# One test for each pair of tiles in the expert loops, in place of one for each round of four

## The chip, the cores and the metric

The kernel runs on one core of one Trainium2 chip. What is measured is the device time of one whole execution in microseconds; the number shown for a kernel is the median of its runs. All arithmetic is in 32 bit floats.

## The reference

A vision tower of four blocks works on 1024 tokens of 192 numbers. Each block is `h = h + mixer(layernorm(h))` and then `h = h + ffn(layernorm(h))`. The first three feed-forward parts are mixtures of experts, and they are what the change touches:

```python
# block 0 (called m0 in the kernel): 16 experts, three picked for each token, and expert 0 for all
topv, topi = jax.lax.top_k(probs, K_ROUTE)                  # K_ROUTE = 3
h = layernorm(gelu(xf @ fc1_w[e] + fc1_b[e])) * ln_w[e] + ln_b[e];  y = h @ fc2_w[e] + fc2_b[e]
# block 1 (m1): 16 experts, two picked, 192 -> 768 -> 192
h = gelu(x @ W1e + b1e);  y = y + ge * (h @ W2e + b2e)
# block 2 (m2): 32 experts, two picked, 192 -> 512 -> 512 -> 64 -> 192
h = gelu(xt @ W1[e] + b1[e]);  h = gelu(h @ W2[e] + b2[e]);  z = h @ W3[e] + b3[e];  out = z @ Wl[e] + bl[e]
```

The fourth block is a state-space mixer and a feed-forward part of splines. The reference computes all experts for all tokens and weighs them; only the picked ones count.

Run on its inputs, the reference's three routers pick each expert so often that, when each expert's tokens are cut into tiles of 128, m0 needs 32 tiles, m1 21 and m2 36.

## The kernel before

Each mixture of experts has three stages. `route_stage` (L881) picks the experts on VectorE, gives every token a slot so that each expert's slots begin at a multiple of 128, and writes into a small integer tensor `expert_of` which expert a tile belongs to; GpSimd scatters the tokens to their slots in HBM (L1043). `expert_loop` (L1177) runs the experts, one tile of 128 slots at a time. `combine_stage` (L1049) gathers the results back.

How many tiles are in use is known only at run time. `m.tiles` is the most there can be (40 for m0, 32 for m1, 48 for m2); the last element of `expert_of` holds the number of rounds of U = 4 tiles that are in use. Each of the five engines reads it into a register at the start of the loop stage (`value_load`, L1143) and runs the same schedule, `pipelined` (L1135).

The schedule goes by turns. A turn takes in one pair of tiles at the first step and works on the pairs before it at the later ones: a step with lag 1 works on the pair of the turn before, a step with lag 2 on the pair before that. A round is two turns. The first two rounds are written out without a condition. Then a loop runs over the rounds 2 to `m.tiles // U` (L1155): if the round is in use (L1156) it does both turns; if it was the last one in use (L1159) it does the LAG = 2 closing turns that empty the pipeline, and GpSimd waits for all stores (`all_stored`, L1255). The two conditions are also looked at in the rounds that are not in use.

The steps of m1 on TensorE in each turn, in this order: `layer1` of the pair before (L1282 and L1287, 48 matmuls), `turn_x` of the new pair (L1211, L1212, transposes), `layer2` of the pair before that (L1328, 24 matmuls). ScalarE does the gelu after layer 1 (L1336). For m2 the order is `layer2` (L1382, 64 matmuls), `layer1` (L1282, L1287), `turn_x`, and `layer34` (L1392, L1398), whose last matmuls wait for VectorE (L1419) in the middle.

SyncE's queue issues all loads of a turn in a fixed order: the two token tiles (`load_x`, L1198), then for each of the two tiles the weights of layer 1 (`load_w`, L872; in m1 and m2 these are two arrays, the second called `late`), then the last layers' weights of the pair before. Before each weight load it reads the expert of the tile from `expert_of` (L868). A weight load waits until the tile that used the buffer one round earlier is done with it. GpSimd stores the results (L1239).

Of the kernel before, what the change touches and what calls it, by code (L numbers as in the profile page):

```python
# [12 lines left out]
I32 = mybir.dt.int32  # L13
U32 = mybir.dt.uint32
ALU = mybir.AluOpType
ACT = mybir.ActivationFunctionType
AX_X = mybir.AxisListType.X
# [16 lines left out]
C_IOTA = C_LT + P  # L34
# [846 lines left out]
def route_stage(nc, T, m, weights, meanwhile=None):  # L881
# [6 lines left out]
    E, K, C, name = m.E, m.K, m.C, m.name  # L888
    with ExitStack() as ctx:
        sb = lambda n, s, dt=F32: ctx.enter_context(nc.sbuf_tensor(f"{name}r_{n}", s, dt))  # L890
# [13 lines left out]
        ends = sb("ends", [P, E])  # L904
# [3 lines left out]
        slot_of = sb("slot_of", [P, C, NT, E])  # L908
        slot_f = sb("slot_f", [P, C, NT])
        past = sb("past", [1, m.tiles, E])  # L910
        map_f = sb("map_f", [1, m.tiles + 1])
        round_used = sb("round_used", [1, m.tiles // U])
        s_c, s_sh, s_e, s_tk, s_rk, s_sl, s_map = sems(
            nc, ctx, f"{name}r", "chain", "shifted", "exps", "taken", "ranks", "slots", "experts")
        iota = T.consts[:, C_IOTA:C_IOTA + E]
# [2 lines left out]
        with nc.Block() as block:  # L918
# [27 lines left out]
            def _(dve):  # L946
                chain = Chain(dve, s_c)
# [29 lines left out]
                for k in range(2, C):  # L977
# [32 lines left out]
                chain(dve.tensor_reduce(map_f[:, 0:m.tiles], past[:, :, :], AX_X, ALU.add))  # L1010
                chain(dve.tensor_scalar(map_f[:, 0:m.tiles], map_f[:, 0:m.tiles], float(E - 1), None, ALU.min))

                chain(dve.tensor_scalar(round_used[:, :], T.consts[0:1, C_IOTA:C_IOTA + m.tiles // U], float(U),
                                        ends[0:1, E - 1:E], ALU.mult, ALU.is_lt))
                chain(dve.tensor_reduce(map_f[:, m.tiles:m.tiles + 1], round_used[:, :], AX_X, ALU.add))
                dve.tensor_copy(m.expert_of[:, :], map_f[:, :]).then_inc(s_map, 1)

                for k in range(K):
# [112 lines left out]
U = 4  # L1131
LAG = 2


def pipelined(eng, m, steps, at_end=None):  # L1135

    rounds, least = m.tiles // U, N_TOK * m.C // (P * U)
    used = eng.value_load(m.expert_of[0:1, m.tiles:m.tiles + 1], min_val=least, max_val=rounds)  # L1143

    def turn(i, q, first_pair=None, last_pair=None):
        for lag, body in steps:
            back, pair = divmod(q - lag, 2)
            if first_pair is not None and q - lag < first_pair or last_pair is not None and q - lag > last_pair:
                continue
            body(eng, Loop(i + back if back else i, isinstance(i, int) and i + back == 0), (2 * pair, 2 * pair + 1))  # L1150

    for i in range(2):
        for q in range(2):
            turn(i, q, first_pair=-2 * i)
    with eng.Fori(2, rounds) as i:  # L1155
        with eng.If(i < used):  # L1156
            for q in range(2):
                turn(i, q)
        with eng.If(i + 1 == used):  # L1159
            for q in range(2, 2 + LAG):  # L1160
                turn(i, q, last_pair=1)
            if at_end:
                at_end(i + 1)


class Loop:
# [10 lines left out]
def expert_loop(nc, T, m, weights, layers, halves=False):  # L1177
# [6 lines left out]
    with ExitStack() as ctx:  # L1184
        sb = lambda n, s, dt=F32: ctx.enter_context(nc.sbuf_tensor(f"{name}e_{n}", s, dt))
# [59 lines left out]
        with nc.Block() as block:  # L1245
# [6 lines left out]

            @block.gpsimd
            def _(pool):
                def all_stored(rounds):  # L1255
                    for u in range(U):
                        pool.wait_ge(s_out[u], rounds * 16)
                pipelined(pool, m, steps["pool"], all_stored)

            @block.tensor  # L1260
# [1021 lines left out]
def tower(nc, a, out):  # L2282

    with ExitStack() as ctx, ExitStack() as early, ExitStack() as soon:
# [30 lines left out]
        for m in (T.m0, T.m1, T.m2):  # L2315

            m.s_scattered, = sems(nc, ctx, m.name, "scattered")
            m.s_gathered = sems(nc, ctx, m.name, *[f"gathered{t}" for t in range(NT)])
            m.s_stored = sems(nc, ctx, m.name, *[f"stored{u}" for u in range(U)])
            if m.biased:  # L2320
                m.gates = sb(f"{m.name}_gates", [P, NT, m.E])
            m.gate = sb(f"{m.name}_gate", [P, m.C, NT])
            m.slots = sb(f"{m.name}_slots", [P, m.C, NT], U32)
            m.expert_of = sb(f"{m.name}_expert_of", [1, m.tiles + 1], I32)
        for name in WEIGHTS:
            if name.startswith(DONE_BEFORE_MIXER):
                T.w[name] = soon.enter_context(nc.sbuf_tensor(name, list(a[name].shape), F32))
# [183 lines left out]
```

## Time and profile before

| | |
|---|---|
| median of 3 runs | 1534.06 us (1533.27 to 1535.3) |
| the profiled execution | 1534.45 us, its span 1532.7 us |
| TensorE busy | 1215.7 us, 79% of the span |
| loop of m0, on TensorE | 136 to 249 us |
| loop of m1, on TensorE | 411 to 526 us |
| loop of m2, on TensorE | 697 to 957 us |
| last stage (splines) | from about 1230 us to the end |

The span is the time from the first instruction to the last; the time of the execution holds 1.75 us more. In the rows below, PE is TensorE's matmuls and PEld its weight loads, DVE is VectorE, ACT ScalarE, POOL GpSimd and SP SyncE; a name with a q (SPq, PEldq) is that engine's sequencer or DMA issue, which is not counted as busy. L1159 is line 1159 of the kernel.

### The profile page before, as it was taken

The page shows a single profiled execution, that of the slowest core. Times are in us where ns is not written, and L with a number is a line of the kernel's source. Part 1 is how long each engine was busy: PE and PEld are TensorE (multiplying, and loading weights), DVE is VectorE, ACT ScalarE, POOL GpSimd, SP SyncE. Part 2 cuts the span into 40 slices and gives each one's busy share as a digit, 9 for nine tenths or more (in the row PEclk, how much of TensorE's full clock was granted, in tenths as well). Part 3 has the DMA queues.
Part 4 walks back from the last instruction along what each step waited for, and adds up shares of the span by engine and source line. Part 5 has one row for each costly group of instructions (what it writes and reads, how often), then busy time and mean ns, then how long its engine had stood idle before and what let it go on. Part 6 is the DMA issues. An engine that isn't in the chain of part 4 may idle for free. (4 is left out here: it accounts for less than half of the span.)

```text
span 1532.7 us, 22989 instructions
## 1 busy us (share of the span) xinstructions
PE 1215.7 (79%) x7352; PEld 940.2 (61%) x7352; DVE 653.2 (43%) x1682; ACT 447.2 (29%) x1059; POOL 276.0 (18%) x363
## 2 busy tenths in 40 slices
PE   6856996396299858807899999097688899999998
PEld 5634664175199726707899898034466344479998
DVE  3452553555011145431111111459243734669990
ACT  1323442042033214202223332033232423245430
POOL 1133333522311142240000000531211000000000
PEclk8866997587599957658999999588589899999999
DMA  7632883100579520044767774103100222212121
GB/s 244 217 112 86 252 252 94 47 2 4 178 247 301 180 72 1 1 172 156 262 236 250 260 268 160 46 13 52 21 1 3 112 78 83 75 62 83 62 83 42
DMA packets 86458, 186.65 MB, mean 122 GB/s; under 512 B 17895, under 2 KB 50251, under 8 KB 80110
## 3 DMA queue, kind: packets, MB, share of 16 engines
q1 hardware_dynamic: 76158, 164.04, 33.8%
q0 software_dynamic: 9792, 20.07, 4.0%
q10 hardware_dynamic: 432, 1.57, 0.3%
q8 instruction: 42, 0.69, 0.2%
q14 instruction: 34, 0.28, 0.1%
HBM read 159.25 MB, written 26.39 MB: 121 GB/s over the span
## 5 line engine op out<-in xcount | busy, mean ns | idle before, releaser
L2252 PE MATMUL ps<-kan_basis,kan_w 128*128 128x512 f32 x384 | 166.9, 598 | 8.9 <-DVE kan_basis L2232 8.9
L2260 PEld LDWEIGHTS ps<-kan_w,kan_basis 128*128 128x128 f32 x1024 | 166.4, 190 | 1.0 <-issue 1.0
L2260 PE MATMUL ps<-kan_w,kan_basis 128*128 128x192 f32 x1024 | 166.8, 326 | 0.3 <-PE ps L2260 0.3
L1382 PE MATMUL ps<-m_h,m2e_w 128*128 128x128 f32 x1152 | 134.1, 278 | 8.3 <-issue 7.6
L2232 DVE SCALAR_TENSOR_TENSOR kan_basis<-kan_knot,kan_spline 128x1024 f32<-128x1024 f32 (+1 forms) x112 | 107.0, 993 | 76.2 <-PE ps L2252 72.0
L1382 PEld LDWEIGHTS ps<-m_h,m2e_w 128*128 128x128 f32 x1152 | 132.2, 194 | 10.6 <-issue 9.6
L2252 PEld LDWEIGHTS ps<-kan_basis,kan_w 128*128 128x128 f32 x384 | 73.7, 192 | 101.7 <-issue 101.7
L1223 DVE COPY m2e_xsT<-ps 128x128 f32<-128x128 f32 x36 | 10.2, 283 | 180.9 <-PE ps L1212 180.9
L1412 ACT ACTIVATE m_h<-ps,m2e_w 128x128 f32<-128x128 f32 x144 | 41.1, 368 | 140.8 <-PE ps L1382 140.8
L236 PE MATMUL ps<-consts,xn 128*96 128x128 f32 x96 | 27.9, 397 | 59.3 <-DVE xn L200 59.3
L1043 POOL DMA_INDIRECT slots_x_out<-xn,m_slots x56 | 56.4, 1006 | 79.5 <-DVE m_slots L1004 63.3
L2169 ACT ACTIVATE kan_near<-kan_dist 128x1024 f32<-128x1024 f32 (+1 forms) x28 | 24.5, 875 | 141.0 <-DVE kan_dist L2203 141.0
L1239 POOL DMA_DIRECT2D slots_y_out<-m2e_y x36 | 19.5, 542 | 252.9 <-DVE m2e_y L1234 249.8
L215 POOL TENSOR_TENSOR n_rstd<-n_var,power 128x1 f32<-128x1 f32 x64 | 37.4, 587 | 145.3 <-DVE n_var L187 145.0
L1336 ACT ACTIVATE m_h<-ps,m1e_w 128x128 f32<-128x128 f32 x144 | 38.4, 398 | 72.6 <-PE ps L1287 72.6
L236 PEld LDWEIGHTS ps<-consts,xn 128*96 128x96 f32 x96 | 12.6, 180 | 71.3 <-DVE xn L200 68.3
L269 ACT ACTIVATE x<-ps 96x256 f32<-96x256 f32 x48 | 18.2, 379 | 120.4 <-PE ps L236 120.3
L1405 ACT ACTIVATE m_h<-ps,m2e_w 128x128 f32<-128x128 f32 x144 | 39.1, 382 | 37.7 <-PE ps L1287 37.7
L1328 PE MATMUL ps<-m1e_w,m_h 128*128 128x192 f32 x288 | 48.8, 327 | 0.0
L1577 ACT ACTIVATE m_hT<-ps,m0e_w 128x128 f32<-128x128 f32 x96 | 35.2, 461 | 46.2 <-PE ps L1552 46.2
L1328 PEld LDWEIGHTS ps<-m1e_w,m_h 128*128 128x128 f32 x288 | 46.5, 190 | 0.2
L1223 DVE COPY m1e_xsT<-ps 128x128 f32<-128x128 f32 x24 | 6.8, 283 | 82.5 <-PE ps L1212 82.5
(462 smaller groups left out, 2303.4 us busy)
## 6 DMA issues: line engine op xcount, KB each, us to landing
m2e_w<-in_e_w SPq DMA_DIRECT2D x36, 1154.0 KB, 7.7
m1e_w<-in_e_w SPq DMA_DIRECT2D x24, 576.0 KB, 5.5
kan_w<-in_kan_w SPq DMA_DIRECT2D x12, 1024.0 KB, 4.8
kan_w<-in_kan_w SPq DMA_DIRECT2D x16, 768.0 KB, 4.1
m0e_w<-in_e_w SPq DMA_DIRECT2D x32, 336.0 KB, 3.8
m0e_w<-in_e_w SPq DMA_DIRECT2D x32, 291.0 KB, 3.5
m1e_w<-in_e_w SPq DMA_DIRECT2D x24, 387.0 KB, 5.0
m2e_w<-in_e_w SPq DMA_DIRECT2D x36, 258.0 KB, 2.8
```

Source lines behind the costliest of these rows:

```text
L215: pool.tensor_tensor(self.rstd[:, t:t + 1], self.var[:, t:t + 1], power, ALU.pow).then_inc(self.s_rstd, 1)
L236: mm = pe.transpose(T.ps[0:DC, bank, col + c * P:col + (c + 1) * P], src[:, t, c * DC:(c + 1) * DC], T.ident)
L1043: pool.indirect_dma_start(T.slots_x, bass.IndirectOffsetOnAxis(m.slots[:, k, t:t + 1], 0), T.xn[:, t, :], None).then_inc(m.s_scattered, 16)
L1328: mm = pe.matmul(out, h1[:, u, j * P:(j + 1) * P], w2[:, u, j * D:(j + 1) * D], start=(j == 0), stop=(j == FC - 1))
L1336: act.activation(h1[:, u, j * P:(j + 1) * P], layer1_out(u, j), ACT.Gelu, bias=w1[:, u, F + j:F + j + 1]).then_inc(s_g, 1)
L1382: mm = pe.matmul(out, w23[:, u, k * F + j * P:k * F + (j + 1) * P], h1[:, u, k * P:(k + 1) * P], start=(k == 0), stop=(k == FC - 1))
L1405: act.activation(h1[:, u, j * P:(j + 1) * P], layer1_out(u, j), ACT.Gelu, bias=w1[:, u, F + j:F + j + 1]).then_inc(s_g1, 1)
L1412: act.activation(h2[:, u, j * P:(j + 1) * P], T.ps[:, 4 * (u % 2) + 2, j * P:(j + 1) * P], ACT.Gelu, bias=w23[:, u, B2 + j:B2 + j + 1]).th ...
L1577: act.activation(hT[:, u, j * P:(j + 1) * P], T.ps[:, 4 * (u % 2) + 2, j * P:(j + 1) * P], ACT.Identity, bias=w2[:, u, LNB + j:LNB + j + 1 ...
L2232: dve.scalar_tensor_tensor(basis[:, b % RING, 0:n], knot[:, u, 0:n], ROUND + k, spline[:, u, 0:n], ALU.is_equal, ALU.mult).then_inc(s_basi ...
L2252: mm = pe.matmul(T.ps[:, 4 * half + j, :], w[:, i % WRING, k * HID + j * P:k * HID + (j + 1) * P], basis[:, b % RING, 0:HALF], start=start ...
L2260: mm = pe.matmul(T.ps[:, 4 * half + t, 0:D], basis[:, b % RING, c * HALF + t * P:c * HALF + (t + 1) * P], w[:, i % WRING, (2 * k + c) * D: ...
```

## The change

The router writes two numbers in place of one: how many rounds have their first pair of tiles in use, and how many have their second. Every engine reads both. In the loop each turn stands under its own condition, and after each turn stands its own copy of the closing turns, so that the loop may end after the first pair of a round.

```diff
-        map_f = sb("map_f", [1, m.tiles + 1])
-        round_used = sb("round_used", [1, m.tiles // U])
+        map_f = sb("map_f", [1, m.tiles + 2])
+        round_used = sb("round_used", [1, 2, m.tiles // U])
...
-                chain(dve.tensor_scalar(round_used[:, :], T.consts[0:1, C_IOTA:C_IOTA + m.tiles // U], float(U),
-                                        ends[0:1, E - 1:E], ALU.mult, ALU.is_lt))
-                chain(dve.tensor_reduce(map_f[:, m.tiles:m.tiles + 1], round_used[:, :], AX_X, ALU.add))
+                for pair in range(2):
+                    chain(dve.tensor_scalar(round_used[:, pair, :],
+                                            T.consts[0:1, C_IOTA + 2 * pair:C_IOTA + 2 * pair + m.tiles:U], 1.0,
+                                            ends[0:1, E - 1:E], ALU.mult, ALU.is_lt))
+                chain(dve.tensor_reduce(map_f[:, m.tiles:m.tiles + 2], round_used[:, :, :], AX_X, ALU.add))
...
-    used = eng.value_load(m.expert_of[0:1, m.tiles:m.tiles + 1], min_val=least, max_val=rounds)
+    with_first, with_second = [eng.value_load(m.expert_of[0:1, m.tiles + pair:m.tiles + pair + 1], min_val=least,
+                                              max_val=rounds) for pair in range(2)]
...
     with eng.Fori(2, rounds) as i:
-        with eng.If(i < used):
-            for q in range(2):
-                turn(i, q)
-        with eng.If(i + 1 == used):
-            for q in range(2, 2 + LAG):
-                turn(i, q, last_pair=1)
-            if at_end:
-                at_end(i + 1)
+        with eng.If(i < with_first):
+            turn(i, 0)
+            with eng.If(i == with_second):
+                for q in range(1, 1 + LAG):
+                    turn(i, q, last_pair=0)
+                if at_end:
+                    at_end(i + 1, i)
+        with eng.If(i < with_second):
+            turn(i, 1)
+            with eng.If(i + 1 == with_first):
+                for q in range(2, 2 + LAG):
+                    turn(i, q, last_pair=1)
+                if at_end:
+                    at_end(i + 1, i + 1)
...
-                def all_stored(rounds):
+                def all_stored(first_pairs, second_pairs):
                     for u in range(U):
-                        pool.wait_ge(s_out[u], rounds * 16)
+                        pool.wait_ge(s_out[u], (first_pairs if u < 2 else second_pairs) * 16)
```

## Rows read from the trace of the kernel before

**Rows 1.** The page, engines: busy us (share of the span) xinstructions

```profile
PE 1215.7 (79%) x7352; PEld 940.2 (61%) x7352; DVE 653.2 (43%) x1682; ACT 447.2 (29%) x1059; POOL 276.0 (18%) x363
```

**Rows 2.** Busy time by stretch, PE: stretch, us, busy (x), PEclk, DMA share, GB/s

```profile
408.00:527.00 119.00, 109.80 (x912) 0.95 0.75 238
694.00:960.00 266.00, 250.38 (x2160) 0.97 0.67 225
...
764.70:773.60 8.90, 8.90 (x64) 0.80 0.75 285
```

**Rows 3.** The page, DMA issues: xcount, KB each, us to landing

```profile
m2e_w<-in_e_w SPq DMA_DIRECT2D x36, 1154.0 KB, 7.7
m1e_w<-in_e_w SPq DMA_DIRECT2D x24, 576.0 KB, 5.5
...
m0e_w<-in_e_w SPq DMA_DIRECT2D x32, 336.0 KB, 3.8
```

**Rows 4.** PE in order of time, end of the m1 loop: start, us, what [idle before]

```profile
495.43 2.94 PE L1282 MATMUL ps<-m1e_xsT,m1e_w 128*128 128x128 f32 x24 [0.85 <-DMA m1e_w<-in_e_late]
...
504.23 2.84 PE L1282 MATMUL ps<-m1e_xsT,m1e_w 128*128 128x128 f32 x24
...
513.71 2.94 PE L1282 MATMUL ps<-m1e_xsT,m1e_w 128*128 128x128 f32 x24 [0.57 <-DMA m1e_w<-in_e_late]
```

**Rows 5.** SyncE's issues in order of time, m1 loop

```profile
491.49 1.43 SPq L872 DMA_DIRECT2D m1e_w<-in_e_w  x2
494.02 0.94 SPq L1198 DMA_DIRECT2D m1e_x<-slots_x_out  x2
...
500.93 1.53 SPq L872 DMA_DIRECT2D m1e_w<-in_e_w  x2
502.72 0.86 SPq L1198 DMA_DIRECT2D m1e_x<-slots_x_out  x2
```

**Rows 6.** SyncE at L1143: ns min/median/max, first and last start; then its next issue

```profile
L1143 SPq TENSOR_LOAD <-m_expert_of x3: 271/272/275, 133.4 to 694.2; - x3
...
133.99 3.46 SPq L1198 DMA_DIRECT2D m0e_x<-slots_x_out  x6
```

**Rows 7.** TensorE's sequencer at the two conditions: ns min/median/max, first and last start

```profile
L1159 PEldq COMPARE_BRANCH  x24: 75/207/4142, 169.9 to 959.3; - x24
...
L1156 PEldq COMPARE_BRANCH  x24: 77/77/210, 157.2 to 959.0; - x24
```

**Rows 8.** PE in order of time, m2 loop, the first matmuls of six turns

```profile
746.38 7.31 PE L1382 MATMUL ps<-m_h,m2e_w 128*128 128x128 f32 x64
...
764.70 9.11 PE L1382 MATMUL ps<-m_h,m2e_w 128*128 128x128 f32 x64 [4.63 <-issue]
...
780.03 7.31 PE L1382 MATMUL ps<-m_h,m2e_w 128*128 128x128 f32 x64
...
794.30 7.41 PE L1382 MATMUL ps<-m_h,m2e_w 128*128 128x128 f32 x64 [0.58 <-issue]
...
807.93 7.31 PE L1382 MATMUL ps<-m_h,m2e_w 128*128 128x128 f32 x64
...
822.24 7.41 PE L1382 MATMUL ps<-m_h,m2e_w 128*128 128x128 f32 x64 [0.61 <-issue]
```

**Rows 9.** Instruction packets by stretch (packets, MB, share): 761:768, 768:1040, 1420:1524

```profile
q8 instruction: 2, 0.03, 1.7%
...
q14 instruction: 2, 0.02, 0.0%
...
q8 instruction: 6, 0.10, 0.4%
```

**Rows 10.** The page, the costliest groups: one line of the last stage

```profile
L2260 PE MATMUL ps<-kan_w,kan_basis 128*128 128x192 f32 x1024 | 166.8, 326 | 0.3 <-PE ps L2260 0.3
```

**Rows 11.** m0 loop in order of time: one turn's weight issues, and ScalarE two turns later

```profile
216.68 3.89 SPq L872 DMA_DIRECT2D m0e_w<-in_e_w  x4
...
225.85 2.20 ACT L1577 ACTIVATE m_hT<-ps,m0e_w 128x128 f32<-128x128 f32 x6 [2.92 <-PE ps L1552]
```

More of the change, by code:

```diff
@@ L2323, in tower @@
             m.slots = sb(f"{m.name}_slots", [P, m.C, NT], U32)
-            m.expert_of = sb(f"{m.name}_expert_of", [1, m.tiles + 1], I32)
+            m.expert_of = sb(f"{m.name}_expert_of", [1, m.tiles + 2], I32)
         for name in WEIGHTS:
```

## The prediction, made before the changed kernel ran

> **What bounds the kernel now.** The page first: TensorE is busy 79% of the span [rows 1]. Then the stretches of the loops, as only they change: of the 119 us around the m1 loop TensorE is busy 109.8, of the 266 us around m2 250.4 [rows 2]. A turn left out is therefore worth a whole turn of TensorE, and a hole made in its work costs its length. Last the tile counts. The loads show 24 tiles run in m1, 36 in m2 and 32 in m0 [rows 3]; the reference's routers need 21, 36 and 32. So m1 runs three tiles for nothing and can end two tiles earlier; m0 and m2 fill their last round and gain nothing. They only pay.
>
> **The turn saved in m1.** TensorE opens a turn with L1282. The last three start at 495.43, 504.23 and 513.71 [rows 4]. With 11 pairs the closing turns start one turn sooner, so the last layer 1 starts where the one before it does now: 513.71 - 504.23 = 9.5 us saved. What follows (closing layers, last stores, the two unused rounds, the barrier) has the same length.
>
> **Given back in m1.** Two of those starts are preceded by a wait for the `late` weights (0.85 and 0.57 us) [rows 4]: the loads come late there. Why, is in SyncE's row of issues. Inside a round the token loads follow the weight loads after 502.72 - 500.93 - 1.53 = 0.26 us; at the end of a round after 494.02 - 491.49 - 1.43 = 1.10 us [rows 5]. The 0.84 us between them are the end of a round: L1159 taken, the loop's own branch, L1156 not taken. The queue issues almost without a pause here, and so the DMAs queued behind a branch all go out later. The change adds a test that jumps and one that doesn't in the middle of each round: nearest to 0.5 of the 0.84 us (0.1 if only the branches themselves count, 0.84 if it costs as much as a round's end). It is met in rounds 2, 3 and 4 before the last loads: 3 x 0.5 = **+1.5 us** (0.3 to 2.5). On TensorE the same tests lie behind queued matmuls of `layer2`; the end of a round shows no hole there now, so nothing.
>
> **The second number read.** At the start of each loop SyncE reads the count at 133.4 and issues the first token load at 133.99 [rows 6]; TensorE stands idle until that load lands. A second read repeats the 0.58 us. Three loops: 3 x 0.58 = **+1.7 us** (0.8 if the two overlap, 1.8). The other engines read beside it. The one more VectorE operation in the router lies beside the scatter on GpSimd (cover gone, it would cost 0.2 us a router): 0.
>
> **The middle of a round in m2.** Here TensorE's turn ends with matmuls that wait for VectorE in their midst, so its sequencer has nothing queued ahead when it comes to the tests. A turn that begins a round starts 822.24 - 807.93 = 14.31 us after the one before, a turn inside a round 807.93 - 794.30 = 13.63 us [rows 8]: the end of a round costs 0.68 us. It has two branches that jump and one that falls through; a jump takes 207 ns and a fall-through 77 [rows 7]. The new middle has one of each: about half, 0.35 us. In 7 rounds: **+2.5 us** (0 if hidden as in m1, 4.8 at the price of a round's end). The Trainium skill (Advanced Engine Details and Errata, Control Flow Timing) has about 108 ns for a compare-and-branch; by it two of them over 7 rounds would be an estimated 1.5 us, but this trace has 207 ns for the one that jumps.
>
> **The code that must be fetched.** This is the largest price. The first time TensorE jumps over the closing turns in m2, the test at L1159 takes 4142 ns instead of 207 [rows 7], the idle time before 764.70 is 4.63 us and ends with nothing that the profile names ("issue"), and the matmuls after it take 9.11 us instead of 7.31 at a granted clock of 0.80, between the levels of 1.2 and 2.4 GHz [rows 2, 8]. Two instruction packets move just then, and none of that queue in the 272 us after [rows 9]: code is fetched once and then stays. The price: 764.70 - 746.38 - 14.31 = 4.0 us, and in the next turn 780.03 - 764.70 - 13.63 = 1.7 us: 5.7 us. Why here and not in m1 or m0? Size. In the last stage six packets come in 104 us, five intervals, in which 104 / 0.163 = 638 matmuls (166.8 us / 1024 = 0.163 us each [rows 10]) and as many weight loads run: one packet is about 256 of TensorE's instructions. Its closing turns in m2 are 200 matmuls and 200 weight loads with some 23 waits, 1.65 packets; in m1 about 209 instructions, 0.8; in m0 0.4. I take it that a packet is fetched ahead when the one before it is entered, since otherwise straight code too would stall at each packet; then a jump over less than one finds its target there, a jump over 1.65 mostly does not. The change puts a second copy of the closing turns in the middle of the round, and TensorE jumps over it in round 2, before it comes to the old one. Counting TensorE's instructions in the program onto the packets, and setting the count so that it fits the times of the fetches in m1 and m2, the old jump goes from packet 24.5 to 26.2; the new one goes from 24.8 to 26.5 and the old one then from 27.5 to 29.1. Both skip a packet: one more stall, **+5.7 us** (0 if the second jump's target, which is only 0.1 inside its packet, turns out to be fetched, since then the stall has only moved; 8 if the fetch is slower under load). In m1 and m0: 0.
> The Trainium skill (Runtime: NRT & Kernel Launch, Instruction fetch mechanics) says that a taken branch whose target isn't in the current window of two pages of 16 KiB forces a fetch, and also that TensorE's instruction memory holds 128 KiB. By the first every later round of m2 would stall too; this trace has one stall, and 207 ns at the other jumps, so it disagrees.
>
> **m0.** SyncE issues the second tile's last weights by 216.68 + 3.89 = 220.6, they land after some 3.8 us [rows 3, 11], and ScalarE reads them in its second half at about 226.9: 2.5 us to spare, less in each round. Six new middles at 0.5 us use up just that: 0 (up to +1.5).
>
> **Sum.** -9.5 + 1.5 + 1.7 + 2.5 + 5.7 = +1.9 us. On the profiled execution, 1534.45 us (span 1532.7 and 1.75 around it), that gives 1536.4; it lies 0.4 above the median, so against the median 1534.06 I say **1536.0 us**. I count 0.2% (3.1 us) as what can be told from no change.
>
> **Rivals.**
> 1. *The extra stall does not come* (the second jump finds its code, or the fetch is in time). For it: the target lies 0.1 packet, some 25 instructions, beyond an edge, and my count may be off by as much. Against: the new jump's ends are clear of an edge, so that one stall at least comes, and all hangs on the second. Sum without 5.7: -3.8, 1530.3 us.
> 2. *The loop no longer fits.* m2's loop body grows on TensorE from about 3.7 to 5.3 packets, and with the one ahead it spans 8 where 6 do now. If TensorE keeps fewer than 8, code is thrown out each round, and at least one stall of 5.7 us comes back in each of the 6 rounds after the first: 1536.0 + 6 x 5.7 = 1570 us, slower. It decides from a memory of 7 packets down; that 6 are kept is shown by the missing packets of [rows 9], 8 by no row. By the 128 KiB of the Trainium skill (the page and section named above) 8 would just fit.
> 3. *The tests and fetches hide.* m1 and m0 show that TensorE can cover a branch. Then only the saved turn and the reads stand: -9.5 + 1.7 = -7.8, 1526.3 us. Against: m2's 0.68 us and 4.63 us are not hidden now.
> 4. *The change doesn't do what it says*: the kernel's router needs more than 22 tiles in m1, through rounding or through my count. Then -9.5 falls away and round 5 pays 0.5 more: 1546 us. Against: 22 tiles are still 11 pairs, so two experts would have to outgrow their tiles, and after the one with 126 tokens the next has 116.
>
> **Chances.** Forecast 0.68, rival 1 0.17, rival 2 0.08, rival 3 0.04, rival 4 0.03. The forecast's own spread is about 1.8 us around +1.9: 0.23 slower by over 0.2%, 0.42 within, 0.03 faster. Rival 1 at -3.8: 0.10 faster, 0.07 within. Rivals 2 and 4 are slower (0.11), rival 3 faster (0.04). Together faster 0.17, within 0.49, slower 0.34. The likeliest case alone runs from 1533 to 1539.5; the range takes in rival 1: 1529.5 to 1540, with some 0.15 left out.
>
> **What will show it.** m1: 22 loads of each kind in place of 24, and the loop shorter by 7 to 8.5 us from first to last matmul; starts of turns 0.2 to 0.5 us further apart than now where SyncE is late. m2: 36 tiles as before; turns inside a round at about 14.0 us where they take 13.63; two waits of over 3 us on TensorE marked "issue", one at the first new test and one at the first old one, each with a slower stretch behind it, and no instruction packets of the large kind in later rounds. The first transposes of each loop 0.6 us later after the barrier. I would be wrong if m2 shows one stall only (rival 1) or one in each round (rival 2), or if m0's loop grows by more than 1.5 us.

## The result, and the profile after

The changed kernel takes 1524.38 us (median of 5 runs, 1524.11 to 1526.02), the kernel before beside it 1533.27 us (5 runs, 1530.53 to 1535.3). The ratio is 0.9947, with a 95% interval of 0.9932 to 0.9961. In a second comparison it was 1523.73 us against 1532.94, ratio 0.9943 (0.9925 to 0.9962). The kernel is some 8.9 us faster. I had predicted 1536.0 us, and 1529.5 to 1540 with some 0.15 left out: the sign of the likeliest case was wrong, and the time lies outside the range.

In the pages of the changed kernel the number of loads answers to [rows 3]. m1 has 22 where it had 24, and m0 and m2 are unchanged. The columns are those of [rows 3] (a second array of each stage is left out).

```profile
m2e_w<-in_e_w SPq DMA_DIRECT2D x36, 1154.0 KB, 7.7
m1e_w<-in_e_w SPq DMA_DIRECT2D x22, 576.0 KB, 5.7
...
m0e_w<-in_e_w SPq DMA_DIRECT2D x32, 336.0 KB, 3.7
```

TensorE's sequencer at the two tests of m2, which answers to [rows 7] (line, engine, operation, count: ns min/median/max, first and last start). L1161 is the new test in the middle of a round, L1168 the one at its end, which was L1159.

```profile
L1161 PEldq COMPARE_BRANCH  x7: 207/207/4312, 739.0 to 913.9; - x7
...
L1168 PEldq COMPARE_BRANCH  x7: 75/207/417, 758.9 to 927.7; - x7
```

One test stalls for 4.3 us, the new one, on its first pass at 739.0. The old one, which stalled for 4.14 us before, takes 0.42 us at most. So there is still one stall, not two. TensorE in order of time, the first matmuls of seven turns in m2, answers to [rows 8]:

```profile
725.79 7.41 PE L1391 MATMUL ps<-m_h,m2e_w 128*128 128x128 f32 x64
...
743.70 9.38 PE L1391 MATMUL ps<-m_h,m2e_w 128*128 128x128 f32 x64 [4.12 <-issue]
...
760.17 7.41 PE L1391 MATMUL ps<-m_h,m2e_w 128*128 128x128 f32 x64 [0.71 <-issue]
...
774.02 7.41 PE L1391 MATMUL ps<-m_h,m2e_w 128*128 128x128 f32 x64
...
788.28 7.41 PE L1391 MATMUL ps<-m_h,m2e_w 128*128 128x128 f32 x64 [0.47 <-issue]
...
802.13 7.41 PE L1391 MATMUL ps<-m_h,m2e_w 128*128 128x128 f32 x64
...
816.39 7.41 PE L1391 MATMUL ps<-m_h,m2e_w 128*128 128x128 f32 x64 [0.46 <-issue]
```

The instruction packets say the same as the tests; they answer to [rows 9]. A packet is one block of 256 of TensorE's instructions. The stretches are 738.9 to 743.3 (the stall), 743.3 to 758.8 (from its end to the first test at L1168) and, inside the second, 752 to 756:

```profile
q8 instruction: 1, 0.02, 1.3%
...
q8 instruction: 2, 0.03, 0.9%
...
q8 instruction: 1, 0.02, 2.1%
```

The packet in the first stretch starts at 740.89, 1.9 us after the test that waits for it. The last one before L1168 starts at 753.22 and has moved by 754.5, 4.3 us before TensorE comes to the old jump at 758.87. So that jump finds its target there.

Two things are to be seen. Behind the stall the 64 matmuls take 9.38 us instead of 7.41, as behind the stall of before. And a round now takes 816.39 - 788.28 = 28.11 us, where it took 822.24 - 794.30 = 27.94 [rows 8]: the middle costs 0.17 us a round, not 0.35.

The end of m1's loop answers to [rows 4]. The last start is at 504.66 instead of 513.71, and SyncE is late by 0.25 to 0.36 us at two of these turns:

```profile
441.75 2.84 PE L1291 MATMUL ps<-m1e_xsT,m1e_w 128*128 128x128 f32 x24
...
495.44 2.94 PE L1291 MATMUL ps<-m1e_xsT,m1e_w 128*128 128x128 f32 x24 [0.36 <-DMA m1e_w<-in_e_late]
...
504.66 2.92 PE L1291 MATMUL ps<-m1e_xsT,m1e_w 128*128 128x128 f32 x24 [0.25 <-DMA m1e_w<-in_e_late]
```

From 441.75 on, seven turns take 62.91 us, 8.99 a turn. Before, in the same view, from 441.91 to 513.71 [rows 4], eight turns took 71.80 us, 8.98 a turn. The saved turn is worth 8.9 us in this profile. The line of before that is not in [rows 4]:

```profile
441.91 2.84 PE L1282 MATMUL ps<-m1e_xsT,m1e_w 128*128 128x128 f32 x24
```

Over the four profiles of each kernel in the table below, the time from the first to the last of all these starts in the loop (twelve before, eleven after) is 99.7 us on the mean before and 91.1 after, 8.5 less.

**Where the time went, stage by stage.** To compare many profiles I read the moments at which TensorE's sequencer passes the barriers between stages. The table has the differences in us (m0, m1 and m2 are the whole loop stages from barrier to barrier). Each kernel was profiled four times; the first number of each is the profile of [rows 1] and of the fences above.

| stage | before, four profiles | after, four profiles | means differ | predicted |
|---|---|---|---|---|
| ahead of m0 | 133.4 135.2 135.1 133.2 | 133.1 135.3 135.3 134.6 | +0.3 | 0 |
| m0 loop | 122.8 124.0 122.9 122.8 | 123.0 123.1 124.6 124.7 | +0.7 | +0.6 |
| m0 to m1 | 152.3 149.2 151.4 151.9 | 150.9 150.8 150.0 149.4 | -0.9 | 0 |
| m1 loop | 124.6 122.4 124.4 123.9 | 116.9 116.2 115.7 116.6 | -7.5 | -7.4 |
| m1 to m2 | 161.1 158.8 162.6 163.7 | 162.6 162.8 163.4 164.1 | +1.7 | 0 |
| m2 loop | 271.9 273.7 271.6 272.6 | 273.7 274.2 273.8 272.5 | +1.1 | +8.8 |
| all behind m2 | 565.2 565.3 565.2 565.4 | 561.3 561.4 561.2 561.2 | -4.0 | 0 |

The sum of the differences is -8.6 us. Two lines carry the miss: the m2 loop, 7.7 us below what I expected, and the stages behind m2, whose instructions the change does not touch, 4.0 us shorter.

In these last stages the work is the same, and the clock is not. The rows are of the first profile of each kernel. The stretches are the two stages of the last block's mixer and of the start of its feed-forward part, from barrier to barrier; the columns are those of [rows 2] with the busy times of all engines, and PEclk behind them. Before:

```profile
1080.90:1139.90 59.00, 50.01 (x216) 36.02 (x216) 22.55 (x56) 11.82 (x40) 12.06 (x16) 0.70 0.02 4
1139.90:1186.60 46.70, 43.82 (x168) 28.64 (x168) 15.79 (x42) 12.37 (x21) 4.38 (x8) 0.90 0.00 0
```

And after:

```profile
1075.10:1132.40 57.30, 47.60 (x216) 34.61 (x216) 22.56 (x56) 11.72 (x40) 12.07 (x16) 0.76 0.02 4
1132.40:1177.40 45.00, 42.15 (x168) 28.26 (x168) 15.80 (x42) 12.38 (x21) 4.38 (x8) 0.93 0.00 1
```

The counts of instructions are equal, VectorE is busy to 0.01 us as long as before, and TensorE's granted clock is 0.76 and 0.93 instead of 0.70 and 0.90, with 2.4 and 1.7 us less of matmul time. On the mean of the four profiles the first of these two stages is 2.2 us shorter, the second 0.2, the others behind m2 together 1.5. One place shows it in single rows: six matmuls of one line at the end of the mixer, before:

```profile
1133.82 2.26 PE L1938 MATMUL ps<-a_out,a3y_gatedT 128*128 128x192 f32 x6 [1.31 <-ACT x L1993]
```

and after, the same six:

```profile
1127.63 1.21 PE L1947 MATMUL ps<-a_out,a3y_gatedT 128*128 128x192 f32 x6 [1.32 <-ACT x L2002]
```

Ahead of both TensorE stood idle for 1.3 us, for the same reason. In the first the clock is already at 1.2 GHz, in the second still at 2.4. The lower level between m1 and m2 goes the other way and costs the changed kernel 2.3 us in one stage of its first profile, 28.7 us at a clock of 0.68 against 26.4 at 0.76; that one belongs to the run, as the third profile of the kernel before has 28.9 us at 0.68 there.

### The profile page after: what moved, and what is told of

Same layout as the page of the kernel before. It is cut to its first block and busy times, and to the rows that moved or that the text cites. A ratio compares the mean times of both kernels' runs of the same rounds, so it can differ in the third digit from the quotient of the medians.

```text
span 1522.7 us, 23051 instructions
## 1 busy us (share of the span) xinstructions
PE 1205.7 (79%) x7276; PEld 930.0 (61%) x7276; DVE 652.7 (43%) x1679; ACT 444.2 (29%) x1047; POOL 274.6 (18%) x361
## 5 line engine op out<-in xcount | busy, mean ns | idle before, releaser
L1345 ACT ACTIVATE m_h<-ps,m1e_w 128x128 f32<-128x128 f32 x132 | 35.3, 400 | 67.5 <-PE ps L1296 67.5
L1337 PE MATMUL ps<-m1e_w,m_h 128*128 128x192 f32 x264 | 44.7, 327 | 0.0
L1337 PEld LDWEIGHTS ps<-m1e_w,m_h 128*128 128x128 f32 x264 | 42.7, 190 | 0.2
```

What stands on the lines that cost most here:

```text
L1337: mm = pe.matmul(out, h1[:, u, j * P:(j + 1) * P], w2[:, u, j * D:(j + 1) * D], start=(j == 0), stop=(j == FC - 1))
L1345: act.activation(h1[:, u, j * P:(j + 1) * P], layer1_out(u, j), ACT.Gelu, bias=w1[:, u, F + j:F + j + 1]).then_inc(s_g, 1)
```

## The experiments

My theory after the two profiles: the saved turn is worth what I said, and the stall of m2 was not doubled but moved, since the second jump's target happens to be fetched already. Rivals: the gain is chance or comes from where later code lies; or the first long jump of a loop stalls wherever it lies, and later ones never do.

Positions such as 2.26 are counted in blocks of 256 instructions, from an edge between two blocks.

**All that the change adds, without the turn.**

```diff
-  T.consts[0:1, C_IOTA + 2 * pair:C_IOTA + 2 * pair + m.tiles:U], 1.0,
+  T.consts[0:1, C_IOTA:C_IOTA + m.tiles:U], 1.0,
```

> The changed kernel with both counts made the same (a second pair counts as used when the first of its round is), so that m1 runs 24 tiles again: all that the change adds, without the turn it saves. Theory: the whole gain of 8.9 us is the saved turn of m1 (8.7 us in the trace: seven turns in 62.3 us where eight took 71.0) with costs of some 3 us against it and some 3 us from later stages in its favour. Without the turn: 1524.4 + 8.7 = 1533.1 us, within 2 us, and in the profile m1 has 24 loads of each kind, 8.9 us a turn. Rival, the additions cost what I predicted (11.4 us over the kernel before): 1544.7 us. Rival, the later stages gain by where their code now lies: then they stand 3 to 5 us ahead here too and the kernel is clearly below 1533, at about 1530.

Measured: 1535.84 us, ratio to before 1.0019 (0.9999 to 1.0038). The m1 stage takes 126.1 us, 9.8 more than the mean of the changed kernel, m2 274.3, and all behind m2 561.1. So without the turn the kernel is not faster than before, even though its last stages have the higher clock: the rival of the later stages is right on those stages and wrong on the sum. It lies 2.7 us above my figure and 8.9 below the rival's that the additions cost 11.4.

**The stall of the kernel before, taken away by its place.** Only TensorE's loop in m2 is moved; behind it the code follows on.

```diff
-    with eng.Fori(2, rounds) as i:
+    if m.name == "m2" and eng.engine == mybir.EngineType.PE:
+        loop = eng.bass.Fori(2, rounds, engines=[eng.engine], head_slot={eng.engine: 68})
+    else:
+        loop = eng.Fori(2, rounds)
+    with loop as i:
```

> The kernel before, in which only TensorE's m2 loop is moved to begin at instruction 68 of a block of 256. Theory: the stall of 4.1 us at L1159 comes because the jump over the closing turns (1.66 blocks) lands two blocks on, where only the next one is fetched ahead. Placed at 68 the jump goes from 2.26 to 3.92, one block on, and that block was ordered 3.5 us earlier: the stall is under 1 us, the slower matmuls behind it come back, and the kernel takes 1533.3 - 5 = 1528.3 us (within 1.5). Rival, any first jump over so much code stalls wherever it lies: 4.1 us at L1159 again and no change, 1533.3 us.

Measured: 1526.51 us, ratio 0.9946 (0.9927 to 0.9965). TensorE's sequencer at the test (L1163 here):

```profile
L1163 PEldq COMPARE_BRANCH  x10: 75/207/350, 756.6 to 950.7; - x10
```

The stall of 4142 ns is gone, 350 are left. The m2 stage takes 267.0 us where it took 271.6 to 273.7. The gain is not the stall's alone: behind m2 this profile has 560.7 us, 4.6 less than the kernel before. An edit that only moves TensorE's code gives a gain as large as the change under study. "Any first jump stalls" has fallen.

**The same start, but the block just entered.** The edit is the one above with 12 in place of 68.

> The kernel before, in which only TensorE's m2 loop is moved to begin at instruction 12 of a block of 256. The jump over the closing turns goes from 2.04 to 3.70 blocks: one block on, like with the start at 68, but the block before it has been entered only 10 instructions, some half a microsecond, earlier. If the next block is ordered when one is entered and takes some 4 us to come, the test at L1159 takes 3 to 4 us, the m2 stage 270 to 272 us, and the kernel about 1532. Rival, it is enough that the target lies in the next block: under 0.6 us at the test, m2 stage 267 us, kernel 1526.5 as with the start at 68.

Measured: 1534.03 us, ratio 1.0002 (0.9986 to 1.0018), m2 stage 272.9 us.

```profile
L1163 PEldq COMPARE_BRANCH  x10: 75/207/4081, 759.2 to 958.8; - x10
```

The target is in the next block in both; entered 10 instructions earlier it stalls for 4.1 us, entered 66 earlier for 0.35. The packets agree: the one that the test waits for starts at 760.66 us here, 1.5 us after the test does (759.15); at 68 it starts at 753.94, 2.6 us before it (756.59). So the next block is ordered when a block is entered and needs some 4 us to come; "the next block is enough" has fallen.

**Two jumps over a block.** The same edit in the changed kernel with 208.

> The changed kernel, in which only TensorE's m2 loop is moved to begin at instruction 208 of a block of 256. The two jumps over closing turns then go from 1.82 to 3.47 and from 4.47 to 6.11 blocks, both two blocks on. Theory of fetching one block ahead: both stall by some 4 us, where the changed kernel has one; with the slower matmuls after it 5 to 6 us more, 1530 us. Rival, the loop has but one stall, at its first long jump, and what comes after is covered by it: 1524.4 us, the second test under 0.5 us.

Measured: 1531.83 us, ratio 0.9986 (0.9970 to 1.0002), m2 stage 279.5 us. The tests, middle (L1165) and end (L1172):

```profile
L1165 PEldq COMPARE_BRANCH  x7: 207/207/4562, 740.6 to 921.1; - x7
...
L1172 PEldq COMPARE_BRANCH  x7: 75/207/3809, 760.5 to 934.9; - x7
```

This is the case that I had predicted for the change itself: two stalls and 6.0 us more in m2 than the mean of the changed kernel's four profiles. The price of 5.7 us for one was right; the count of stalls was not. The whole kernel is 7.5 us slower than the changed one, as this profile also has 565.3 us behind m2 instead of 561.3.

**The stall moved to the second test.** The same edit with 68.

> The changed kernel, in which only TensorE's m2 loop is moved to begin at instruction 68 of a block of 256. The two jumps over closing turns go from 1.27 to 2.93 blocks (one block on, ordered 70 instructions earlier) and from 3.93 to 5.57 (two blocks on). Theory of one block fetched ahead: the first test takes under 0.6 us and the second about 4 us, one stall as in the changed kernel but at the other test: 1524.4 us within 2 us, the m2 stage at 273.7 us within 1 us. Rival, what decides is that the first long jump of the loop stalls and what follows is covered: 4 us at the first test, under 0.5 at the second.

Measured: 1532.97 us, ratio 0.9996 (0.9983 to 1.0009). The two tests behave as the theory said, 446 ns and 4096 ns, but the time does not: the m2 stage takes 278.8 us, as long as with two stalls. TensorE in order of time shows the reason:

```profile
736.90 1.26 PE L1395 MATMUL ps<-m_h,m2e_w 128*128 128x128 f32 x9 [0.25 <-issue]
740.75 7.93 PE L1395 MATMUL ps<-m_h,m2e_w 128*128 128x128 f32 x55 [2.58 <-issue]
...
759.56 5.68 PE L1395 MATMUL ps<-m_h,m2e_w 128*128 128x128 f32 x26 [4.49 <-issue]
```

The first jump lands at 2.92 blocks by the exact count, 21 instructions short of an edge. TensorE's sequencer runs the next test, two register operations, nine matmuls and ten weight loads, 22 instructions, and TensorE stands still for 2.6 us: the block behind the edge was ordered only when the jump entered the one before it. Its packet starts at 738.49, 2.4 us after the jump at 736.06. A jump to the end of a block that is there has its stall at the edge, where no branch is to be seen. The kernel before at 68 lands at 3.92 and has none, because what stands there is the end of the loop, which jumps back into code that is already held. That the halt comes within one instruction of where the count puts the edge is the best evidence for the rule. (The time of the whole kernel also holds 564.6 us behind m2, 3.3 more than in the changed one.)

**m1 alone and m2 alone.** In one the new loop is used only for m1, in the other only for m2:

```diff
+def pipelined(eng, m, steps, at_end=None):
+    (pipelined_pairs if m.name in ("m1",) else pipelined_rounds)(eng, m, steps, at_end)
```

> The changed kernel, in which m0 and m2 keep the loop of before (one condition for each round) and only m1 has the new one. Theory: m2 in the changed kernel is 2.1 us longer and m0 the same as before, so this one takes 1524.4 - 2.1 = 1522.3 us, 11 us below the kernel before. Rival, the m2 loop's own costs are hidden by something later: 1524.4. Rival, part of the 4.6 us that the changed kernel gains after 985 us hangs on where the code of these stages lies: it is 1 to 3 us slower than the changed kernel.

Measured: 1517.56 us, ratio 0.9891 (0.9860 to 0.9922), 4.7 us better than I expected and 15.7 below the kernel before. The m1 stage takes 116.0 us. The m2 stage takes 266.1, because the stall is gone there: the test that cost 4142 ns takes 445 at most. Behind m2 it has 564.1 us, 2.8 more than the changed kernel, as the third expectation had it; the gain in m2 is larger.

```profile
L1199 PEldq COMPARE_BRANCH  x10: 75/207/445, 749.3 to 943.7; - x10
```

I had overlooked that m1's longer code moves m2's. Counted afterwards from the program, it moves it by 211 instructions, so that the jump goes from 25.14 to 26.79, one block on. By the same count m2 alone was then foretold:

> The changed kernel, in which m0 and m1 keep the loop of before and only m2 has the new one. No turn is saved anywhere. By the counts of instructions the m2 loop begins at 22.33 blocks of 256 plus the offset of some 0.03 to 0.13 that fits the runs so far; its two long jumps go from 23.34 to 24.98 and from 25.98 to 27.63 plus that offset, so the first lands two blocks on, just past an edge, and the second one on, but its own block was entered only a few instructions earlier. Theory of one block ordered on entering and 4 us to come: both stall by about 4 us, the m2 stage takes 277 to 280 us and the kernel about 1533.5 + 7 = 1540 us. Rival, with the m2 loop where the kernel before has it there is one stall, as in the changed kernel: 273.7 us for the stage and 1535.5 us.

Measured: 1533.93 us, ratio 1.0010 (0.9991 to 1.0028). The two tests take 4503 and 4258 ns and the m2 stage 279.3 us, as said.

```profile
L1161 PEldq COMPARE_BRANCH  x7: 207/207/4503, 742.1 to 922.7; - x7
...
L1168 PEldq COMPARE_BRANCH  x7: 75/207/4258, 761.8 to 936.5; - x7
```

The kernel's time is 6 us below my figure all the same: in its profile the stages between m1 and m2 take 158.5 us and all behind m2 561.6, 3.1 and 3.7 us less than the mean of the kernel before. The stage could be foretold, the sum could not.

**The second read.**

```diff
-    used = eng.value_load(...)
+    used, _ = [eng.value_load(...) for _ in range(2)]
```

> The kernel before, with every engine reading the count of rounds twice at the start of each of the three loops: the second read of the change alone. By my prediction 0.58 us a loop, 1.7 us in all: SyncE's first token load is issued 0.58 us later after the barrier that opens the stage in each loop, and the first transposes come as much later. Rival: the loads of the first weights, not of the tokens, release the first matmuls in m0 or m1, and then less than 0.6 us in all is seen. In the runs either is below what can be told, so the profile decides: from barrier to first transposes in m0, m1 and m2.

Measured: 1533.58 us, ratio 1.0002 (0.9988 to 1.0015). From the barrier to the first token load it is 1.20, 1.59 and 1.20 us in the three loops where the kernel before has 0.64 each time; the first transposes come 3.11, 3.72 and 3.11 us after the barrier, before 2.60, 2.69 and 2.86. That is 0.5, 1.0 and 0.25 us, together 1.8: my 1.7 stands. In the changed kernel it is 0.49, 0.55 and 0.28. To the first matmuls with an expert's weights it is more in m1: over the four profiles of each kernel these come 0.5, 1.1 and 0.3 us later after the barrier in the changed one, together 1.9.

**Chance of the run, or the kernel?** The stages behind m2 were 4.0 us shorter with the same instructions. Both kernels were profiled again, unedited.

> The changed kernel once more, nothing edited. Its first profile has the stages after the m2 loop 4.0 us shorter than the kernel before (561.3 against 565.2 us), the stages between m1 and m2 1.6 us longer, those between m0 and m1 1.4 us shorter, with the same instructions. Theory: these are stretches that TensorE's granted clock happened to give at one or the other level, and they change from run to run. Then the runs spread over 8 us or more as those of the kernel before do, the stages after m2 take anything from 560.7 to 565.8 us in the second profile, and the median lies above the first one, at 1526 to 1529 us; the m1 and m2 stages stay within 1 us of 116.9 and 273.7. Rival, these stages gain by the change itself: 561.3 us again and a median of 1524.4.

> The kernel before once more, nothing edited, for its profile alone. Theory as for the changed kernel's second profile: m2 stage within 1 us of 271.9, test at L1159 about 4.1 us, m1 stage 122.8 to 125.6, and the stages after m2 anywhere from 560.7 to 565.8 us. Rival: 565.2 again.

> The kernel before, a third profile, nothing edited. Asked: does the time of the stages after the m2 loop belong to the kernel or to the run? It was 565.2 and 565.3 us in its two profiles, 561.3 and 561.4 in those of the changed kernel, with the same instructions. If it belongs to the run, four more profiles mix: at least one of this kernel below 564. If it belongs to the kernel: 565.2 within 0.7 us.

> The kernel before, a fourth profile, with the same question and the same two answers: below 564 us after the m2 stage in one of the two if it belongs to the run, 565.2 within 0.7 us in both if to the kernel.

> The changed kernel, a third profile, nothing edited. If the time of the stages after m2 belongs to the run: above 562.5 us in at least one of the two. If to the kernel: 561.3 within 0.7 us. The m1 stage within 1 us of 116.9 and the m2 stage within 1 of 273.7, with one stall at the first test, either way.

> The changed kernel, a fourth profile, with the same question and answers as the third.

My theory, that it is chance of the run, fell: the eight profiles take 565.2 to 565.4 us and 561.2 to 561.4 (the table above). Whole runs of one kernel do vary, by 13.8 us in one set of 29 runs of the kernel before (1526.5 to 1540.3), and the granted clock varies with them: the three runs above 1537 us have 0.851 to 0.855, the three below 1530.5 have 0.858 to 0.861. In the eight profiles that variation sits in the stages up to the end of m2. And single stages behind it can differ by 4 us while their sum does not: the stage from 1139.9 us on takes 46.7 us in the first profile of the kernel before and 42.9 in the second. The other variants have one value or the other: 560.7 to 561.6 with full rounds, with m2 alone and with the kernel before at 68; 564.1 to 565.8 with both placings of the changed kernel's loop, with m1 alone, with the kernel before at 12, with the second read and with the last kernel below.

**TensorE's later code, moved.** In each kernel only TensorE's code from the stage behind m2 on is moved, to about where the other kernel has it.

```diff
             def _(pe):
+                if m.name == "m2":
+                    pe.addr_align(256, offset=247, max_nops=0)
```

> The kernel before, in which only TensorE's code from the stage behind the m2 loop on is moved: it begins at instruction 247 of a block of 256, about where the changed kernel has it (0.89 blocks plus the offset, against 0.99 plus the offset before). The stages after m2 took 565.2 to 565.4 us in four profiles of the kernel before and 561.2 to 561.4 in four of the changed one. Theory: the place of TensorE's code against the blocks decides, and they take 561.3 here, within 1 us. Rival: something else that the change leaves behind (when the stage starts, the code of the other engines) decides, and they take 565.3 within 0.5 us. The m1 and m2 stages stay as in the kernel before.

> The changed kernel, in which only TensorE's code from the stage behind the m2 loop on is moved: it begins at instruction 20 of a block of 256, about where the kernel before has it. Theory as for its counterpart: the place of TensorE's code decides, and the stages after m2 take 565.3 us within 1. Rival: 561.3 within 0.5 us.

Measured: the kernel before gets 561.7 us behind m2 (one run, 1531.79 us), 3.6 less than in all four of its own profiles. The changed kernel stays at 561.1 (one run, 1524.26 us). So moving TensorE's code alone can bring these 4 us, and moving it does not always take them away. The theory holds in one direction and fails in the other. In the kernel before with its late code moved, the two stages look like those of the changed kernel:

```profile
1081.80:1139.30 57.50, 47.84 (x216) 34.64 (x216) 22.55 (x56) 11.72 (x40) 12.07 (x16) 0.75 0.02 4
1139.30:1184.20 44.90, 42.12 (x168) 28.20 (x168) 15.80 (x42) 12.38 (x21) 4.39 (x8) 0.93 0.00 0
```

**A version without either.** The closing turns stand behind the loop, once for each ending, and the loop runs over the full rounds only, with the count as its bound. (The router writes the counts less the rounds that are always in use, and each engine adds these again when it reads them.)

```diff
-    with eng.Fori(2, rounds) as i:
-        with eng.If(i < with_first):
...
+    with eng.Fori(2, with_second) as i:
+        for q in range(2):
+            turn(i, q)
+    last = with_first - 1
+    with eng.If(with_second == with_first):
+        for q in range(2, 2 + LAG):
+            turn(last, q, last_pair=1)
...
+    with eng.If(with_second < with_first):
+        turn(last, 0)
+        for q in range(1, 1 + LAG):
+            turn(last, q, last_pair=0)
```

> The changed kernel with the closing turns taken out of the loop. The loop runs over the full rounds only (its end is the second count, read from memory), without a condition in it, and behind it stand both endings, each under its condition: the closing turns after a full round, or one turn and the closing turns after half a round. It computes the same. Theory: no jump over unfetched code while matmuls run (4.9 us in m2), no tests in the loops (1 to 2 us), and GpSimd, which ends each loop stage last, does not go through unused rounds (2.1 us in m2, 1.4 in m1, 1.4 in m0): 1524.4 - 11 = 1513 us, and 1511 to 1516. Rival: the drain of 3 us at the stage's end hides the unused rounds: 1518. Rival: the jump to the ending stalls as it did before in m1 and in m2, once each: 4 us more, 1517 to 1522.

Measured: 1512.79 us, ratio 0.9856 (0.9836 to 0.9877), 21 us below the kernel before, which took 1534.01 beside it: the fastest of all. m0 takes 121.8 us, m1 113.3, m2 260.8; before they took 122.8, 124.6 and 271.9 in the first profile. TensorE in m2:

```profile
790.76 7.31 PE L1391 MATMUL ps<-m_h,m2e_w 128*128 128x128 f32 x64
...
818.06 7.31 PE L1391 MATMUL ps<-m_h,m2e_w 128*128 128x128 f32 x64
```

A round takes 27.30 us instead of 27.94. One test still stalls, the last one:

```profile
L1167 PEldq COMPARE_BRANCH  x3: 80/358/3609, 247.7 to 936.8; - x3
```

It stands behind the closing turns, when TensorE has no matmuls left, and costs nothing: TensorE is ready for the barrier at 940.5 us, GpSimd's drain ends only at 944.4. The rival that this stall would cost 4 us has fallen. And the unused rounds are gone from GpSimd, whose drain ends the stage. It went through three of them in m2, from 960.1 us to the drain at 962.9 in the kernel before and from 955.0 to 957.1 in the changed one:

```profile
L1245 POOLq DRAIN  x1: 2997/2997/2997, 962.9 to 962.9; - x1
```

```profile
L1254 POOLq DRAIN  x1: 2992/2992/2992, 957.1 to 957.1; - x1
```

Here it has 0.7 us from the last wait to the drain. The rival that the drain would hide these rounds has fallen; the drain follows them.

## Why the prediction was wrong, step by step

- **The turn saved in m1**: 9.5 us predicted, 8.9 measured in the first profile (71.80 - 62.91) and 8.5 on the mean of four, with what is given back already taken off. I had priced it by the one turn that contained a wait for `late`; the mean of all eight is 8.98.
- **Given back in m1** by SyncE's tests: 1.5 predicted, 0.1 measured (8.99 against 8.98 a turn). The waits for `late` came in three turns, 0.38, 0.36 and 0.25 us, where before two had 0.85 and 0.57: a turn without a wait takes 8.70 to 8.71 us in both kernels, so that the waits alone differ. Full rounds does not settle it: the eleven intervals take 101.2 us there, 98.2 to 100.4 in the kernel before, but 101.7 with m2 alone, which has the old loop in m1. So no cost stands clear of the spread. The stage as a whole came out at -7.5 for -7.4 by luck: the turns gave 8.5 where I had 8.0 (9.5 - 1.5), and the read took 1.1 for 0.6. What follows the last layer 1 has the same length, as said (19.4 and 19.3 us to the barrier).
- **The second number read**: right, 1.7 predicted; to the first transposes 1.3 in the changed kernel's profile and 1.8 when tried alone, to the first matmuls with weights 1.9.
- **m0**: as said, 0.7 us longer on the mean, 0.5 of it the read. The profiles of one kernel differ by 1.2 and 1.7 us here, so the rest says nothing.
- **The middle of a round in m2**: the mechanism was right, the size was not: 0.17 us a round, 1.2 in all, for 2.5. Taking half of the price of a round's end was too much; the middle has no register arithmetic of the loop and its two branches are 0.28 us (207 and 77 ns), so that some of it must be hidden; where was not tried.
- **The code that must be fetched**: this is the step that failed. Its rule was right and is now shown: blocks of 256 instructions, the next one ordered on entering a block, some 4 us to come, code held afterwards, 5.7 us a stall with the slower matmuls behind it (4.9 to 6.0 between stages of kernels that differ in the placing alone; 5.5 to 7.4 by the turns of the kernel before's four profiles, of which I had read the first). So was its first application, the new jump that stalls. What failed was its second application, "both skip a packet": one more stall was put at +5.7 us and measured 0, as the old jump takes 417 ns at most and its target's packet had moved 4.3 us earlier. Behind it stands one number, that the old jump "goes from 27.5 to 29.1". The stalls and non-stalls of the kernels that I did not place (before, after, m1 alone, m2 alone) fit only if every position is 0.03 to 0.13 block beyond the count from the program's start, where I had put 0.2; with that the target is at 28.9 to 29.0, in a block that was ordered when TensorE entered the one before it, several us earlier. The prediction named this as its weak point and gave it 0.17. As it was worth 5.7 us and hung on some 25 instructions in 256, it deserved nearer one half.
  The Trainium skill (Runtime: NRT & Kernel Launch, Instruction fetch mechanics) says that the sequencer fetches the next page of 256 instructions while it executes the current one. The placings at 12 and 68 agree, with 4081 and 350 ns.
- **Rival 1** is what happened, but at 1530.3 it was still 5.9 us too high; the middles account for 1.3 of it, the stages that the change does not touch for 2.9, m2's unused rounds for 0.6, and the kernel before was 0.8 us faster beside it than the median I started from.
- **The other rivals** fell. The loop fits: its 5.3 blocks and the one ahead stay, as no packet of TensorE's queue moves from 766 to 950 us. The stall of 4.3 us and the middles of 0.17 us are not hidden, and m1 has 22 loads, not more.
- **What no step had**: the last stages, 4.0 us shorter in every profile. I had taken for granted that what follows a stage is the same if its instructions are. It was not, at a granted clock of 0.76 for 0.70. This is the part that no rival contained. It is not alone in putting the time outside the range: with 4.0 us more it would be some 1528.4, still 1.1 below. The unused rounds of m2, which no term had, became shorter by 0.6 us, 2.1 for 2.8.

Settled are the stall, its place and its price, the saved turn, the read and the middles. Of the gain the m1 loop gives 7.5 us and the stages behind m2 give 4.0, which no saved work explains; m0, m2 and the rest take back some 3. Open is why TensorE's clock goes one way or the other in the last stages. It belongs to the kernel and not to the run, and the place of TensorE's code can change it; what decides was not found. I did not count the 1.7 us between m1 and m2 as an effect, as each kernel's own profiles differ by 1.5 to 5 us there.

## What to carry to other kernels

Code that a loop jumps over has a price on its first pass that depends on where the code lies: look for one long test on TensorE in the trace, and either place the loop so that the jump lands in the next block with some 4 us of work ahead of it and behind it, or take the rarely run code out of the loop altogether, as the fastest version here does. After any change of a kernel's length, compare stage by stage from barrier to barrier, before a gain or a loss of less than 1% is credited to the edit; here moving code by itself was worth 0.5%, in its profile 5.5 us in the loop and 4.6 behind it. If a prediction hangs on a position that is known only to a tenth of a block, give both outcomes nearly equal chances.

## What the runs showed of the hardware

- A jump into the very next block can stall by its full price when its own block was entered just before (4.08 us with 10 instructions, 0.35 with 66), and a jump that does not stall can leave a stall of 2.6 us at the next edge.
- A stall of 4 us costs 5 to 7: the 64 matmuls behind it take 8.7 to 10.3 us instead of 7.3, at a granted clock of 0.70 to 0.80 instead of 1 where it was read.
- TensorE's code stays once it has come: with a loop of 5.3 blocks and one ahead of it no instruction packet of its queue moves from 766 to 950 us, and the later jumps take 207 ns.
- A packet that a test waits for starts 1.1 to 2.2 us after the test does, and such a test takes 3.6 to 4.6 us.
- Stages with the same instructions took 561.2 to 561.4 us in four profiles of one kernel and 565.2 to 565.4 in four of the other, while whole runs of one kernel spread over 13.8 us.
